# The second product of the 64-feature tail in QKV: two pieces on partitions 0 to 63 and 64 to 127

## The chip, the cores and the metric

The kernel runs on one core of one Trainium2 chip. The metric is the device time of one execution in microseconds (us). TensorE (PE, with its weight loads as PEld) multiplies, VectorE (DVE), ScalarE (ACT) and GpSimd (POOL) work elementwise, and SyncE (SP) issues most of the DMAs.

## What is computed

One transformer block with conditioning, for a batch of 2 sequences of 2048 rows with 576 features, 16 heads of 36 and a hidden width of 2304, all in float32:

```
mod = silu(c) @ ada_w.T + ada_b      # shift, scale, gate for attention and for the MLP; both gates through tanh
h   = rmsnorm(x, g1, 576) * (1 + scale_msa) + shift_msa
qkv = h @ qkv_w.T + qkv_b            # 1728 outputs: q, k, v of 16 heads
q, k = rmsnorm(q, qg, 36) * 36 ** -0.5, rmsnorm(k, kg, 36)
o   = softmax(q @ k.T) @ v
x   = x + gate_msa * (o @ proj_w.T + proj_b)
h2  = rmsnorm(x, g2, 576) * (1 + scale_mlp) + shift_mlp
x   = x + gate_mlp * (gelu(h2 @ fc1_w.T + fc1_b) @ fc2_w.T + fc2_b)
```

## The kernel before

Two phases follow each other: `qkv_phase` (modulation, norm, QKV product, norms of q and k, stores of q, k and v) and `main_phase` (attention, projection, MLP). The change lies in `qkv_phase`.

**The split in two parts.** A float32 value is held as a high part in the type float32r, and a low part, the rest. A product of weights w and activations a is made of three: w_hi with a_hi, w_lo with a_hi, w_hi with a_lo (function `passes`). The low part of the weights with the low part of the activations is left out.

**The 576 features** stand in KC = 5 chunks of 128 partitions: KF = 4 whole ones, and the last has TL = 64 features, the tail, which stands in it twice: partitions 0 to 63 and 64 to 127. The weights' last chunk holds the tail's rows twice, in w_hi as in w_lo. Of the activations, `h_hi[:, r, KF]` holds the tail's high part on partitions 0 to 63 and its low part on 64 to 127 (written there by `low`, L70, over the high part). So one product of w_hi with it over 128 partitions makes w_hi times high and w_hi times low at once, and the tail has two products instead of three. The second, w_lo with `h_hi`, runs over all 128 partitions too, and so adds w_lo times low.

**The work on TensorE.** The rows of x go in blocks of 512, alternating between the two sequences (r = 0, 1), eight blocks in all. A block has four tiles (t) of 128 rows. In a tile the 1728 outputs are four pieces of 432 columns, one PSUM bank each, and the tile runs in two halves (h): pieces 0 and 1, then 2 and 3. In a half the loop goes over the chunks k, the products n of a chunk, and the two pieces q; the stationary operand is a 128 x 128 piece of the activations, the moving one 128 x 432 of the weights. Each product brings its own weight load. That makes 4 x 3 + 2 = 14 pairs of products in a half, 28 products; `mm.then_inc(qkv_mm, 1)` is on the last. All tiles: 32 x 2 halves. After the second half TensorE transposes q and k of the tile before (`turn`, L568), for which it waits until VectorE has scaled them (`scale_done`, L464). In tile t = 1 the sums of squares and the spread of the norm for the next block stand in between.

**The other engines in a tile.** VectorE takes each half out of PSUM (`evac`, L479 and L481), sums the squares per head (L519), makes and applies the scale of the tile before (L457 to L464) and takes the low part of the transposed q and k (L470). ScalarE squares (L380), takes roots (L384) and the high part of the transposed (L390). In tile t = 2 it prepares the next block: `affine` of the five chunks (L309), then one copy of the whole block into `h_hi` (L326), for which GpSimd waits to make the low parts (L297, L70); `hlo_done` then lets TensorE start the next block. The first block is prepared chunk by chunk ahead of the loop: ScalarE's `affine` (L309) and copy (L371), VectorE's low parts (L69, L70), and ScalarE then splits the last two pieces of the weights (L349).

**In attention**, the values of the middle keys (L1396 and L1397) go into two column halves of the array: 64 columns of head A to PSUM partitions 0 to 63, 37 of head B to 64 to 100. They are float32 products, each of them two instructions in the trace; scores (L1385) and the other values (L1410) use all columns. In the setup, the modulation (L542) uses 64 partitions for the tail's product and 128 for the others.

The order of all this is the order of the code on each engine, with semaphores between the engines; no scheduler moves anything.

Of the kernel before, what the change touches and what calls it, by code (L numbers as in the profile page):

```python
# [9 lines left out]
F32R = mybir.dt.float32r  # L10
ACT = mybir.ActivationFunctionType
# [3 lines left out]
P = 128  # L15
# [3 lines left out]
KF = D // P  # L19
TL = D - KF * P  # L20
KC = KF + 1
DP = KC * P
BLK = 512
# [5 lines left out]
PIECE = 3 * D // 4  # L29
# [15 lines left out]
def wait(eng, sem, value):  # L45

    if isinstance(value, int) and value <= 0:
        return
    eng.wait_ge(sem, value)


def iterate(eng, count, body):

    body(0, True, False)
    with eng.Fori(1, count - 1) as it:
        body(it, False, False)
    body(count - 1, False, True)


def passes(k, w_hi, w_lo, a_hi, a_lo):  # L60


    return ((w_hi, a_hi), (w_lo, a_hi), (w_hi, a_lo)) if k < KF else ((w_hi, a_hi), (w_lo, a_hi))
# [51 lines left out]
def qkv_phase(nc, ctx, sb, ps, xT, cT, ada, adan, adab, wqkv, qkvb, pb, f1b, f2b, gains, qk_hi, qk_lo, v_s, m_s,  # L115
# [5 lines left out]
    with ExitStack() as st:  # L121
# [17 lines left out]
        tmp = sb(st, "tmp", [P, KC, BLK])  # L139
        rs = sb(st, "rs", [P, TPB, 2])  # L140
        h_hi = sb(st, "h_hi", [P, 2, KC, BLK], F32R)
        h_lo = sb(st, "h_lo", [P, 2, KF, BLK], F32R)
        sq_hi = sb(st, "sq_hi", [P, BLK], F32R)
        sq_lo = sb(st, "sq_lo", [P, BLK], F32R)
        stq = sb(st, "stq", [P, 2, 2 * D])
# [45 lines left out]
        with nc.Block() as block:  # L191
# [111 lines left out]
            def norm_act(act, i):  # L303
                act.wait_ge(ss_done, i + 1)
                wait(act, xr_done, i)
                act.activation(rs[:], RT, ACT.Sqrt).then_inc(nrm_done, 1)

            def affine(act, r, m):
                act.activation(tmp[:, m], tmp[:, m], ACT.Identity, bias=mod[:, SHIFT_MSA, m, r:r + 1],  # L309
                               scale=mod[:, SCALE_MSA, m, r:r + 1]).then_inc(aff_done, 1)  # L310

            def prep_act(act, i, r, part):

                if part == 0:
                    act.wait_ge(x_ld[r], 16 * (i // B + 1) if isinstance(i, int) else 8 * (i - r) + 16)
                    act.wait_ge(hlo_done, i)
                    act.activation(tmp[:], xb[:, r], ACT.Square).then_inc(sq_done, 1)
                elif part == 1:
                    norm_act(act, i)
                elif part == 2:  # L320
                    act.wait_ge(xr_done, i + 1)
                    for m in range(KC):
                        affine(act, r, m)
                    act.wait_ge(aff_done, KC * (i + 1))
                    wait(act, qkv_mm, 2 * TPB * (i - 1))
                    act.activation(h_hi[:, r], tmp[:], ACT.Copy).then_inc(hhi_done, 1)  # L326

            def reciprocal(dve, i):
# [16 lines left out]
            @block.scalar  # L345
            def _(act):
                def split_w(q):
                    act.wait_ge(w_ld[q], 16)
                    act.activation(w_hi[:, :, q * PIECE:(q + 1) * PIECE], raw[q], ACT.Copy).then_inc(whi_done, 1)  # L349

                act.wait_ge(c_ld, 16)
                act.activation(c_e[:], c_t[:], ACT.Exp, scale=-1.0).then_inc(c_exp, 1)
                act.wait_ge(c_silu, 1)
                act.activation(warm[:], c_e[:, 0, 0:1], ACT.Sqrt)
                act.wait_ge(cb_mm, 1)
                for b in range(B):
                    act.activation(c_b[:, b, 0:KF * P], ps[:, 6 + b, :], ACT.Copy).then_inc(cb_done, 1)
                act.activation(c_b[:, :, KF * P:D], CT, ACT.Copy).then_inc(cb_done, 1)

                act.wait_ge(x_ld[0], 16)  # L360
                for m in range(KC):
                    act.activation(tmp[:, m], xb[:, 0, m], ACT.Square).then_inc(sq0_done, 1)
                split_w(0)
                norm_act(act, 0)
                split_w(1)
                for m in range(KC):
                    act.wait_ge(xr0_done, m + 1) if m < KF else act.wait_ge(xr_done, 1)
                    act.wait_ge(mod_one, m + 1)
                    affine(act, 0, m)
                    act.wait_ge(aff_done, m + 1)  # L370
                    act.activation(h_hi[:, 0, m], tmp[:, m], ACT.Copy).then_inc(hhi0_done, 1)  # L371
                split_w(2)
                split_w(3)
                act.wait_ge(wlo_last, 1)

                def tile(i, t):
                    tt = TPB * i + t
                    act.wait_ge(evac_done, 2 * tt + 2)
                    wait(act, red_done, tt)
                    act.activation(sqb, stq[:, t % 2], ACT.Square).then_inc(sqt_done, 1)  # L380
                    if not (isinstance(tt, int) and tt == 0):
                        turned(tt - 1)
                    act.wait_ge(red_done, tt + 1)
                    act.activation(rt[:], ssb[:], ACT.Sqrt).then_inc(rt_done, 1)  # L384

                def turned(tt):

                    act.wait_ge(turn_mm, tt + 1)
                    wait(act, tq_dma, 32 * tt)
                    act.activation(tq_hi.rearrange("p c n -> p (c n)"), TP, ACT.Copy).then_inc(tqhi_done, 1)  # L390

                def body(it, first, last):
                    for r in range(B):
                        i = B * it + r
                        for t in range(TPB):
                            if t < 3 and not (last and r == 1):
                                prep_act(act, i + 1, 1 - r, t)
                            tile(i, t)
                iterate(act, NIT, body)
                turned(NTILES - 1)  # L400
                act.wait_ge(modn_add, 2 * NIT)
                for g in (GATE_MSA, GATE_MLP):
                    act.activation(mod[:, g], mod[:, g], ACT.Tanh).then_inc(tanh_done, 1)
# [132 lines left out]
            def _(pe):  # L536
                def modulate(s, m):

                    out = MOD1[m] if s else MOD0[:, m]
                    for k in range(KC):  # L540
                        rows = slice(0, P if k < KF else TL)
                        mm = pe.matmul(out, aw01[rows, s, k, m * P:(m + 1) * P], c_s[rows, k],  # L542
                                       start=k == 0, stop=k == KC - 1)
                    return mm
# [11 lines left out]
                def spread_norm(i):  # L556

                    pe.wait_ge(r_done, i + 1)
                    for t in range(TPB):
                        mm = pe.matmul(RB[:, t * P:(t + 1) * P], rs[:, t, 0:1].to_broadcast([P, P]), ident[:], start=True, stop=True)  # L560
                    mm.then_inc(rb_mm, 1)
# [11 lines left out]
                for b in range(B):  # L573
                    for k in range(KC):
                        rows = slice(0, P if k < KF else TL)
                        out = ps[:, 6 + b, k * P:(k + 1) * P] if k < KF else CT[:, b]
                        mm = pe.matmul(out, c_s[rows, k, b:b + 1].to_broadcast([P if k < KF else TL, P]),
                                       ident[rows, rows], start=True, stop=True)
                mm.then_inc(cb_mm, 1)
                pe.wait_ge(aw_ld[0], 16)  # L580
                for m in range(KC):
                    mm = modulate(0, m)
# [10 lines left out]
                def tile(i, r, t, first, last):  # L593
                    tt = TPB * i + t
                    cols = slice(t * P, (t + 1) * P)
                    for h in range(2):
                        if first and r == 0 and t == 0:
                            pe.wait_ge(wlo_done, h + 2)
                            if h == 1:
                                pe.wait_ge(wlo_last, 1)  # L600
                        else:
                            pe.wait_ge(evac_done, 2 * tt + h - 1)
                        for k in range(KC):
                            for n, (w, a) in enumerate(passes(k, w_hi, w_lo, h_hi, h_lo)):
                                for q in (2 * h, 2 * h + 1):
                                    mm = pe.matmul(ps[:, q, 0:PIECE], a[:, r, k, cols], w[:, k, q * PIECE:(q + 1) * PIECE],  # L606
                                                   start=k == 0 and n == 0, stop=k == KF and n == 1)
                        mm.then_inc(qkv_mm, 1)
                        if t == 1 and h == 0 and not (last and r == 1):
                            sum_squares(i + 1)  # L610
                        if t == 1 and h == 1 and not (last and r == 1):
                            spread_norm(i + 1)
                    if not (first and r == 0 and t == 0):
                        turn(tt - 1, t + 1)
# [973 lines left out]
```

## Time and profile before

| | us |
|---|---|
| median of 3 runs (2960.25 to 2960.90) | 2960.52 |
| profiled execution, whole | 2961.68 |
| its span, first to last instruction | 2959.8 |
| TensorE busy in the span | 2900.7 |
| QKV stage at full clock, 50.30 to 447.60 | 397.30 |
| TensorE busy in that stage | 393.36 |

Times in the views count from the start of the span. The timeline gives start, length, engine, line, operation, and what it works on: `128*128 128x432` is 128 rows by 128 columns of the array, and 128 partitions by 432 elements written. Like instructions in a row are merged, with their number (x2); the length is then that from the first's start to the last's end. Products are pipelined: the length of one (0.36 us for 432 columns) is longer than the distance of two starts, so starts are to be compared. What stands in square brackets is idle time of the engine before the instruction, and what is taken to have ended it.

### The profile page before, as it was taken

Reading aid. Unit: us, or ns where it says so; the run is one execution under the profiler, and the core shown is the slowest. Engines: PE = TensorE matmul, PEld = TensorE weight load, DVE = VectorE, ACT = ScalarE, POOL = GpSimd, SP = SyncE. Lnnn points to the kernel's source line nnn. Section 1 sums busy time; section 2 is a strip of 40 time slices with the busy share of each in tenths; the row PEclk is TensorE's granted clock in tenths of the full one; section 3 lists DMA queues with packets and bytes.
Section 4 is the critical chain, followed back from the end, with each engine's and each line's share of the span. In section 5 each row is a group of like instructions: output and inputs, shape, how many; then the busy total and the mean of one; then the engine's idle time right before and its main releaser. Section 6 shows DMA issues by size and latency. Waiting matters only on the chain.

```text
span 2959.8 us, 35431 instructions
## 1 busy us (share of the span) xinstructions
PE 2900.7 (98%) x13080; PEld 2194.8 (74%) x13080; DVE 1971.7 (67%) x2687; ACT 1581.8 (53%) x1926; POOL 220.1 (7%) x153
## 2 busy tenths in 40 slices
PE   8999996999999999999999999999999999999998
PEld 7999994666666666666666666688888888888886
DVE  5777775899888888888888887844343342424332
ACT  3333324677676676776776766634344343434342
POOL 3232301000000000000000000090000000000000
PEclk9999997999999999999999999999999999999999
DMA  5465545222222222322223223342222222322121
GB/s 211 150 194 160 177 142 157 63 82 76 75 83 76 74 72 75 86 77 79 79 62 86 73 76 95 116 139 89 72 85 72 80 77 91 102 77 88 41 68 45
DMA packets 238407, 282.85 MB, mean 96 GB/s; under 512 B 34912, under 2 KB 143968, under 8 KB 237344
## 3 DMA queue, kind: packets, MB, share of 16 engines
q1 hardware_dynamic: 232992, 270.18, 30.0%
q10 hardware_dynamic: 5248, 10.49, 1.0%
q8 instruction: 100, 1.64, 0.2%
q14 instruction: 67, 0.55, 0.1%
HBM read 195.66 MB, written 84.67 MB: 95 GB/s over the span
## 4 chain that ended last, share of the span: by engine, by line
PE 82%; DVE 1%; ACT 1%; SPq 0%; DMA 0%; issue 0%; POOL 0%; DVEq 0%; ACTq 0%; POOLq 0%
PE ps L1385 16%; PE ps L1410 16%; PE ps L1469 15%; PE ps L1452 15%; PE ps L1397 13%; PE ps L1428 4%; PE ps L1396 2%; ACT gated L1092 1%; DVE x L1267 0%; SPq L874 0%; DVE x L1271 0%; DVE x L1273 0%; DVE w_lo L1261 0%; DMA kT<-qk_hi_scratch 0%; POOL kT L1007 0%
## 5 line engine op out<-in xcount | busy, mean ns | idle before, releaser
L1039 ACT ACTIVATE p_r<-ps 128x1024 f32<-128x1024 f32 x512 | 491.9, 1024 | 423.6 <-PE ps L1385 423.6
L1216 DVE TENSOR_TENSOR p_lo<-p_r,p_hi 128x1024 fp32r<-128x1024 f32 x512 | 613.2, 1218 | 0.0
L1385 PE MATMUL ps<-qT,kT 110*128 110x512 f32 x2048 | 573.6, 397 | 21.2 <-DMA qT<-m_scratch 19.8
L1385 PEld LDWEIGHTS ps<-qT,kT 110*128 110x128 f32 x2048 | 382.8, 190 | 155.4 <-issue 51.4
L1039 ACT ACTIVATE prob<-ps 128x1024 f32<-128x1024 f32 x512 | 483.5, 1030 | 2.1 <-PE ps L1385 1.6
L1396 PE MATMUL ps<-prob,vp 128*64 128x512 f32 x1024 | 453.1, 595 | 0.0
L1397 PE MATMUL ps<-prob,vp 128*37 128x512 f32 x1024 | 451.7, 594 | 0.0
L1338 DVE TENSOR_TENSOR a_lo<-act,a_hi 128x512 fp32r<-128x512 f32 x144 | 102.7, 713 | 518.9 <-ACT a_hi L1082 518.9
L1210 DVE CAST p_hi<-p_r 128x1024 fp32r<-128x1024 f32 x512 | 350.1, 694 | 135.0 <-ACT p_r L1039 133.6
L1469 PE MATMUL ps<-a_hi,w 128*128 128x512 f32 x1296 | 415.6, 393 | 0.6 <-DVE a_lo L1338 0.6
L1410 PE MATMUL ps<-p_hi,vx 128*128 128x512 f32 x1024 | 404.1, 395 | 0.1
L1410 PE MATMUL ps<-p_lo,vx 128*128 128x512 f32 x1024 | 403.2, 394 | 0.0
L1080 ACT ACTIVATE act<-ps,f1b_t 128x512 f32<-128x512 f32 x144 | 99.2, 689 | 503.8 <-PE ps L1452 503.8
L1397 PEld LDWEIGHTS ps<-prob,vp 128*37 128x37 f32 x1024 | 111.5, 114 | 247.7 <-issue 247.7
L1452 PE MATMUL ps<-mh_hi,w_hi 128*128 128x512 f32 x720 | 282.2, 392 | 1.2 <-DVE w_lo L1261 1.2
L1469 PEld LDWEIGHTS ps<-a_hi,w 128*128 128x128 f32 x1296 | 243.3, 188 | 53.6 <-DVE a_lo L1338 1.0
L1469 PE MATMUL ps<-a_lo,w 128*128 128x512 f32 x720 | 280.6, 390 | 0.0
L1452 PE MATMUL ps<-mh_hi,w_lo 128*128 128x512 f32 x720 | 280.1, 389 | 0.0
L1410 PEld LDWEIGHTS ps<-p_hi,vx 128*128 128x128 f32 x1024 | 192.5, 188 | 45.6 <-issue 1.6
L1410 PEld LDWEIGHTS ps<-p_lo,vx 128*128 128x128 f32 x1024 | 193.6, 189 | 43.1
L1452 PE MATMUL ps<-mh_lo,w_hi 128*128 128x512 f32 x576 | 224.7, 390 | 0.0
L606 PE MATMUL ps<-w_hi,h_hi 128*128 128x432 f32 x640 | 182.2, 366 | 4.6 <-DVE h_hi L70 4.6
(165 smaller groups left out, 3612.5 us busy)
## 6 DMA issues: line engine op xcount, KB each, us to landing
w_raw<-w SPq DMA_DIRECT2D x144, 320.0 KB, 2.9
qk_hi_scratch<-aw SPq DMA_DIRECT2D x32, 576.0 KB, 3.1
qk_lo_scratch<-aw SPq DMA_DIRECT2D x32, 576.0 KB, 4.4
kT<-qk_hi_scratch SPq DMA_DIRECT2D x128, 144.0 KB
qT<-qk_hi_scratch SPq DMA_DIRECT2D x128, 144.0 KB
v_scratch<-stv SPq DMA_DIRECT2D x32, 512.0 KB, 2.6
vp<-v_scratch SPq DMA_DIRECT2D x16, 1024.0 KB, 9.1
xb<-xT SPq DMA_DIRECT2D x8, 1280.0 KB, 10.0
```

What stands on the lines that cost most here:

```text
L606: mm = pe.matmul(ps[:, q, 0:PIECE], a[:, r, k, cols], w[:, k, q * PIECE:(q + 1) * PIECE], start=k == 0 and n == 0, stop=k == KF and n == 1)
L1039: act.activation(out, ps[:, 2 * slot:2 * slot + 2, :].rearrange("p a b -> p (a b)"), ACT.Exp).then_inc(exp_done, 1)
L1210: dve.tensor_copy(p_hi[:, q % HIGHS], p_r[:, j]).then_inc(phi_done, 1)
L1216: dve.tensor_tensor(p_lo[:, j], p_r[:, j], f32(p_hi[:, q % HIGHS]), ALU.subtract).then_inc(plo_done, 1)
L1338: dve.tensor_tensor(a_lo[:, slot], act32[:, slot], f32(a_hi[:, slot]), ALU.subtract).then_inc(alo_done, 1)
L1385: mm = pe.matmul(ps[:, 2 * (entry % RING) + h, :], kT[r][:, h, kt * P:(kt + 1) * P], qT[:, u % 2, h], start=True, stop=True)
L1396: pe.matmul(OA[0:64], vp[r][:, kt, 0:64], prob[:, j, 0:BLK], start=False, stop=False)
L1397: pe.matmul(OBK[64:VW], vp[r][:, kt, 64:VW], prob[:, j, BLK:2 * BLK], start=False, stop=False).then_inc(fv_mm, 1)
L1410: mm = pe.matmul(out, vx[r][:, j, h], part[:, h * BLK:(h + 1) * BLK], start=j == 0 and n == 0, stop=j == NS - 1 and n == 1)
L1428: mm = pe.matmul(proj_bank(i, m), w[:, k, m * P:(m + 1) * P], a[:, k], start=k == 0 and n == 0, stop=k == KF and n == 1)
L1452: mm = pe.matmul(ps[:, 5 + slot, :], w[:, slot, c], a[:, i % 2, c], start=c == 0 and n == 0, stop=c == KF and n == 1)
L1469: mm = pe.matmul(ps[:, m, :], w, a[:, slot], start=k == 0 and n == 0, stop=k == FC - 1 and n == len(parts) - 1)
```

## The change

The second product of the tail (k = KF, n = 1) no longer runs over all 128 partitions. The even piece of a pair (q = 2h) takes partitions 0 to 63 of `w_lo` and `h_hi`, the tail's high part; the odd piece takes partitions 64 to 127 of `w_lo` and of a new buffer `h_tail`, which holds the tail's high part there. ScalarE writes `h_tail` from `tmp` with a copy of 64 x 512 just ahead of the copy into `h_hi`: once ahead of the loop for block 0, and once for each of the seven further blocks. The product of w_lo with the tail's low part is gone. The number of products stays.

```diff
+        h_tail = sb(st, "h_tail", [P, 2, BLK], F32R)
...
                     act.wait_ge(aff_done, KC * (i + 1))
                     wait(act, qkv_mm, 2 * TPB * (i - 1))
+                    act.activation(h_tail[TL:P, r], tmp[TL:P, KF], ACT.Copy)
                     act.activation(h_hi[:, r], tmp[:], ACT.Copy).then_inc(hhi_done, 1)
...
                     act.wait_ge(aff_done, m + 1)
+                    if m == KF:
+                        act.activation(h_tail[TL:P, 0], tmp[TL:P, KF], ACT.Copy)
                     act.activation(h_hi[:, 0, m], tmp[:, m], ACT.Copy).then_inc(hhi0_done, 1)
...
                                 for q in (2 * h, 2 * h + 1):
-                                    mm = pe.matmul(ps[:, q, 0:PIECE], a[:, r, k, cols], w[:, k, q * PIECE:(q + 1) * PIECE],
+                                    left, ps_of = a[:, r, k, cols], slice(0, P)
+                                    if k == KF and n == 1:
+                                        ps_of = slice(0, TL) if q == 2 * h else slice(TL, P)
+                                        left = a[0:TL, r, k, cols] if q == 2 * h else h_tail[TL:P, r, cols]
+                                    mm = pe.matmul(ps[:, q, 0:PIECE], left, w[ps_of, k, q * PIECE:(q + 1) * PIECE],
                                                    start=k == 0 and n == 0, stop=k == KF and n == 1)
                         mm.then_inc(qkv_mm, 1)
```

The order on TensorE at the end of a half tile, before (x2 are the two pieces; the last two rows begin the next half):

```order
L606 MATMUL ps<-w_hi,h_lo 128x432 x2
L606 MATMUL ps<-w_hi,h_hi 128x432 x2
L606 MATMUL ps<-w_lo,h_hi 128x432 x2
L606 MATMUL ps<-w_hi,h_hi 128x432 x2
L606 MATMUL ps<-w_lo,h_hi 128x432 x2
```

Both pieces of each product share their stationary operand. The same place now, on TensorE:

```order
L614 MATMUL ps<-w_hi,h_lo 128x432 x2
L614 MATMUL ps<-w_hi,h_hi 128x432 x2
L614 MATMUL ps<-w_lo,h_hi 128x432
L614 MATMUL ps<-w_lo,h_tail 128x432
L614 MATMUL ps<-w_hi,h_hi 128x432 x2
```

The place in the order is kept; the two pieces of the pair now have different stationary operands.

ScalarE ahead of the loop, the last two chunks of block 0 and the split of the third piece of the weights, before:

```order
L309 ACTIVATE tmp<-tmp,mod 128x512
L371 ACTIVATE h_hi<-tmp 128x512
L309 ACTIVATE tmp<-tmp,mod 128x512
L371 ACTIVATE h_hi<-tmp 128x512
L349 ACTIVATE w_hi<-aw 128x5x432
```

Each chunk has one `affine` and one copy. The same place now, on ScalarE:

```order
L310 ACTIVATE tmp<-tmp,mod 128x512
L375 ACTIVATE h_hi<-tmp 128x512
L310 ACTIVATE tmp<-tmp,mod 128x512
L374 ACTIVATE h_tail<-tmp 64x512
L375 ACTIVATE h_hi<-tmp 128x512
L351 ACTIVATE w_hi<-aw 128x5x432
```

One copy is added, between the last `affine` and the copy that VectorE's last low part waits for.

## Rows read from the trace of the kernel before

**Rows 1.** The page's engines: busy us, share of the span, instructions.

```profile
PE 2900.7 (98%) x13080; PEld 2194.8 (74%) x13080; DVE 1971.7 (67%) x2687; ACT 1581.8 (53%) x1926; POOL 220.1 (7%) x153
```

**Rows 2.** Table of stretches, QKV at full clock: length, busy us and instructions, clock.

```profile
50.30:447.60 397.30, 393.36 (x2160) 373.94 (x2160) 295.61 (x423) 132.98 (x148) 105.70 (x57) 1.00 0.49 158
```

**Rows 3.** Timeline of PE, middle of QKV: start us, length us, what.

```profile
205.93 0.56 PE L606 MATMUL ps<-w_hi,h_lo 128*128 128x432 f32 x2
206.32 0.56 PE L606 MATMUL ps<-w_hi,h_hi 128*128 128x432 f32 x2
```

**Rows 4.** List of waits, QKV at full clock: total us, times, longest us.

```profile
PE ps L568 <- DVE stq L464: 3.8, 7, 1.0
```

**Rows 5.** Timeline of PE in attention, into column halves and back.

```profile
515.81 1.07 PE L1385 MATMUL ps<-qT,kT 110*128 110x512 f32 x4
516.50 0.39 PE L1385 MATMUL ps<-qT,kT 110*128 110x512 f32 x1
516.81 0.64 PE L1396 MATMUL ps<-prob,vp 128*64 128x512 f32 x1
516.82 1.05 PE L1397 MATMUL ps<-prob,vp 128*37 128x512 f32 x2
517.29 0.59 PE L1396 MATMUL ps<-prob,vp 128*64 128x512 f32 x1
523.30 0.59 PE L1396 MATMUL ps<-prob,vp 128*64 128x512 f32 x1
523.82 0.50 PE L1385 MATMUL ps<-qT,kT 110*128 110x512 f32 x1
524.16 0.40 PE L1385 MATMUL ps<-qT,kT 110*128 110x512 f32 x1
```

**Rows 6.** Timeline of PEld at the same place.

```profile
516.27 0.19 PEld L1385 LDWEIGHTS ps<-qT,kT 110*128 110x128 f32 x1
516.81 0.13 PEld L1396 LDWEIGHTS ps<-prob,vp 128*64 128x64 f32 x1 [0.35 <-ACT p_r L1039]
```

**Rows 7.** Line L542 in the setup: ns min/median/max, forms; then its timeline, PE.

```profile
L542 PEld LDWEIGHTS ps<-c_s,aw x100: 285/333/335, 9.6 to 39.4; 128*128 128x128 f32 x80, 64*128 64x128 f32 x20
10.87 0.56 PE L542 MATMUL ps<-c_s,aw 128*128 128x2 f32 x2
11.08 0.35 PE L542 MATMUL ps<-c_s,aw 128*128 128x2 f32 x1
11.36 0.37 PE L542 MATMUL ps<-c_s,aw 64*128 64x2 f32 x1
```

**Rows 8.** Timeline of DVE and PE in the last tile of block 0.

```profile
92.52 0.74 DVE L479 TENSOR_TENSOR stq<-ps,bias 128x576 f32<-128x576 f32 x1
94.79 0.56 PE L606 MATMUL ps<-w_lo,h_hi 128*128 128x432 f32 x2
95.82 1.20 PE L568 MATMUL ps<-ident,stq 128*128 128x128 f32 x9 [0.47 <-DVE stq L464]
```

**Rows 9.** Timeline of ACT, DVE and PE at the start of QKV.

```profile
43.00 0.63 ACT L371 ACTIVATE h_hi<-tmp 128x512 fp32r<-128x512 f32 x1
43.54 1.99 ACT L349 ACTIVATE w_hi<-aw 128x2160 fp32r<-128x2160 f32 x1
43.66 0.69 DVE L70 TENSOR_TENSOR h_hi<-tmp,h_hi 64x512 fp32r<-64x512 f32 x1 [0.67 <-ACT h_hi L371]
44.41 1.09 PE L606 MATMUL ps<-w_hi,h_hi 128*128 128x432 f32 x2 [4.62 <-DVE h_hi L70]
```

**Rows 10.** Timeline of ACT, POOL and PE, preparing block 1.

```profile
81.90 2.34 ACT L326 ACTIVATE h_hi<-tmp 128x2560 fp32r<-128x2560 f32 x1
84.54 1.17 ACT L380 ACTIVATE w_raw<-stq 128x1152 f32<-128x1152 f32 x1 [0.30 <-DVE stv L481]
89.02 1.69 POOL L70 TENSOR_TENSOR h_hi<-tmp,h_hi 64x512 fp32r<-64x512 f32 x1
96.78 0.64 PE L606 MATMUL ps<-w_hi,h_hi 128*128 128x432 f32 x2
```

## What I expected, written before the change was run

> **What bounds the kernel now.** Read the engine shares first: TensorE holds 98% of the span and no other engine comes near it [rows 1]. The change lies in the QKV stage alone, so the next view is the table of that stretch: of 397.30 us the array is busy 393.36 at the full granted clock, VectorE 295.61, ScalarE 132.98 [rows 2]. What the array gains or loses there moves the end one for one, except where it waits already. The timeline of the array shows pairs of products of 432 columns starting 0.39 us apart [rows 3]; call one product's slot 0.197. There are 14 pairs in each of 64 half tiles, and the last of each is changed: 64 pairs. The list of waits names the one place where the array stands: seven times the transposes wait for VectorE's scaling, 3.8 us in all by the ends of the products [rows 4].
>
> **Part 1: what two products side by side save.** Before, the second product of the tail is two slots with 128 rows each, 0.39 us. After, each product takes 64 rows, the even piece the upper half of the array and the odd piece the lower, with results in two different banks. No pair of row halves stands in this trace, but pairs of column halves do: in attention, L1396 and L1397 start 0.01 us apart (516.81 and 516.82) and the pairs follow each other at (523.30 - 517.29) / 14 = 0.43 us [rows 5], with both halves of the array at work. I take it that row halves run together as column halves do. Then the pair costs one slot and the 0.01 us of skew, and saves 0.197 - 0.01 = 0.19 us. This is the gain that the change can have, 64 x 0.19 = 12.2 us if nothing else happened.
>
> **Part 2: what going into halves and back costs.** The same rows show the price. Whole-array products of L1385 follow each other at (1.07 - 0.39) / 3 = 0.23 us; the first half-array product comes 0.31 after the last of them (0.08 too late); the second comes 0.48 after the first instead of 0.43 (0.05); the next whole product comes 0.52 after the last half product (0.09), and the one behind it 0.34 later instead of 0.23 (0.11) [rows 5]. Together 0.33 us for one trip. The weight loads say why: inside a stream the weights of the next product go in under the running one, but at 516.81 the weight load and the product of L1396 start together (the exponential p_r named there is none that L1396 reads), and at 523.82 the first whole product is 0.50 long instead of 0.39 [rows 5, 6]. The array is first emptied, then the weights are loaded in the open. Here the halves' weights have 128 columns instead of 64, and loads of those two widths take 0.19 and 0.13 us [rows 6]; add 0.06. A trip costs 0.39.
>
> The Trainium skill, page "TensorEngine Tiling (Array Packing)", section Key Properties, says that changing the tiling mode, and not only the tile, drains the engine. The trace agrees, with the 0.31 and 0.52 us above. By that page's section on theoretical speedup (contraction of at most 64: up to twice as fast) alone, with no drain counted, the sum would be the 12.2 us of gain of Part 1.
>
> The row-wise split itself has one row, in the setup: the modulation product goes from 128 to 64 rows, and there the start follows 0.28 us after the one before, where 0.21 is the rule (10.87, 11.08, 11.36) [rows 7]. So the emptying is no peculiarity of columns. Those products have two columns, and their weight loads take 0.33 us against 0.19 later [rows 6, 7], so these are rows of a slower array than that of the stage. They are bound by weight loads, so an open load costs little extra; they bound the trip from below at 2 x 0.07 = 0.14 us. I take 0.39, since the attention rows have the clock, the type of stream and the hidden loads of the stage that is changed. One pair is then one trip less one saved slot: 0.39 - 0.19 = +0.20 us, and 64 of them 12.8 us.
>
> **Part 3: what the waits swallow.** In the last tile of a block, second half, the last product pair starts at 94.79 and the transposes at 95.82, where two slots (0.39) would do: 0.64 us of waiting for VectorE's scaling, L464 [rows 8]. Is VectorE late by itself, or would it move with the array? Its evacuation of the first half starts at 92.52 without a wait before it; that half was done 14 pairs (5.5 us) before 95.18, at 89.7. So VectorE is late by itself, and the two pairs of that tile cost nothing: 2 x 0.20 = 0.40 fits into 0.64. Seven such waits [rows 4] take up 7 x 0.40 = 2.8 us, less than the 3.8 us there are. That leaves 50 pairs, +10.0 us.
>
> **Part 4: the copies of the tail.** ScalarE gets eight more copies of 64 x 512. The first lies in the open: the array's start at 44.41 waits for VectorE's last subtraction (43.66), which waits for ScalarE's last copy of h_hi (43.00), and the new copy goes in ahead of that one. A copy of 128 x 512 holds ScalarE for 43.54 - 43.00 = 0.54 us [rows 9], and no row has a ScalarE copy of 64 partitions: between half of it and all, and I take all. So +0.5 us; the splits of the third and fourth weight pieces queue behind it on ScalarE and move by the same, with the array. The other seven come ahead of the copy of the whole block (81.90, 2.34 us). GpSimd's h_lo, which waits for that, ends with L70 at 89.02 + 1.69 = 90.71, and the array wants it at 96.78 [rows 10]: 6 us of cover for 0.5. On ScalarE itself the square of the next tile (84.54) stands behind it, with 0.30 us idle before it; the two pairs of that tile push VectorE's evacuation, for which the square waits, by 0.40 more. Cover 0.70 against 0.54: nothing. If the pairs cost nothing, 0.24 each time would come through to the seven waits, 1.7 us. No DMA is added or moved, and the SP and GpSimd queues keep their order.
>
> **The sum.** +12.8 - 2.8 + 0.5 = +10.5 us. The profiled execution took 2961.68 us (span 2959.8 and 1.9 around it), 1.16 over the median of the runs shown, 2960.52. On the profiled one's own time it comes to 2972.2, on the median 2971.0. I forecast 2971. Its own range: trips from 0.34 (column halves' weights as they are) to 0.44 move a pair between 0.15 and 0.25, the sum between 50 x 0.15 + 0.5 = 8 and 50 x 0.25 + 0.5 = 13: 2968 to 2974, and one more on both sides, since the first products are slow (1.09 us for two at 44.41, 0.56 for two later [rows 3, 9]) and no row tells how long they stay so after a later start.
>
> **Rivals.**
>
> *Packing without a price* (not slower, in fact faster). The array might take 64-row weights under a running 128-row product when both are row-wise, so that Part 2 vanishes and 64 x 0.19 = 12.2 us are saved. Of these the seven waits give back 7 x 0.38 = 2.7 (they grow as the array comes earlier) and the uncovered copies up to 1.7, and the start costs 0.5: -7.3 to -9.0, 2951.5 to 2953. It decides as soon as the trip costs less than a slot. Against it speak the 0.28 at 11.36 and the weights that start only then [rows 7]. The Trainium skill's page "TensorE: Matmul & The Clock Gate", section Part 3, has row tiles starting some 4 ns apart and a gain from them; the gain is that of this rival, and the trace has the skew (0.01) but also the drain.
>
> *A cheap trip.* The row-wise trip costs as little as the setup rows say, 0.14, up to half way to 0.39: a pair between -0.05 and +0.08, the sum between -2 and +4.5: 2958.5 to 2965, with some 2962 in the middle. For it: the only row-wise rows. Against: those hide the load.
>
> *The halves do not run together* (the change does not do what it says). Two slots stay, and the trip is paid on top: 64 x 0.39 = 25 us, of which the waits now take all their 3.8, plus 0.5: +21.7, 2982. Against it: the 0.01 us between the column halves [rows 5].
>
> **How the numbers follow.** Forecast 74%, cheap trip 10%, halves not together 8%, packing without a price 8%. The range 2961 to 2976 holds the forecast's own and half of the cheap trip; outside lie 2982, the 2952 and the lower half of the cheap trip, about two in ten. What a measurement of this kernel can tell from no change is 0.2%, 5.9 us: up to 2966.4. Faster 0.09 (the free packing and a sliver), same 0.14 (the cheap trip and the lowest edge of the forecast), slower 0.77.
>
> **What would show it.** In the timeline of the changed kernel, in the middle of the stage: the two products of the tail start about 0.01 us apart, 0.28 or more after the last whole product, their weight loads start with them, and the next whole product follows some 0.27 or more after them with its weight load in the open, so that from the last product ahead of the pair to the second one behind it 0.4 us are lost over a steady stream. The stage lasts some 10 us longer, the seven waits of L568 for VectorE shrink from 3.8 to about 1 us, the array starts at about 44.9, and attention and all later stages keep their length. The forecast is wrong if the weight loads of the halves start under the running product, or if the starts of the two halves lie a whole slot apart.

## The result

The changed kernel takes 2972.1 us (median of 7 runs) against 2960.9 us for the kernel before beside it (7 runs): ratio 1.0033, interval 1.0023 to 1.0042, so 11.2 us more. Forecast were 10.5 more. The profiled execution has a span of 2970.4 us, 10.6 more than before, and the last matmuls of QKV start at 456.87 instead of 447.34.

### The profile after

The page's line of the engines, which answers to [rows 1]:

```profile
PE 2909.8 (98%) x13080; PEld 2178.3 (73%) x13080; DVE 1973.4 (66%) x2687; ACT 1587.8 (53%) x1934; POOL 220.3 (7%) x153
```

TensorE is busy for 9.1 us more, and its weight loads for 16.5 us less: the two loads of a pair lie over each other, which is 64 x 0.18 = 11.5 us of that.

The timeline of PE in the middle of QKV, over one trip into row halves and back with a whole product behind it; then PEld at the same place. They answer to [rows 5] and [rows 6]:

```profile
207.32 0.56 PE L614 MATMUL ps<-w_hi,h_hi 128*128 128x432 f32 x2
207.81 0.46 PE L614 MATMUL ps<-w_lo,h_hi 64*128 64x432 f32 x1
207.81 0.46 PE L614 MATMUL ps<-w_lo,h_tail 64*128 64x432 f32 x1
208.21 0.66 PE L614 MATMUL ps<-w_hi,h_hi 128*128 128x432 f32 x2
208.70 0.36 PE L614 MATMUL ps<-w_lo,h_hi 128*128 128x432 f32 x1
```

```profile
207.81 0.18 PEld L614 LDWEIGHTS ps<-w_lo,h_hi 64*128 64x128 f32 x1 [0.29 <-issue]
207.81 0.18 PEld L614 LDWEIGHTS ps<-w_lo,h_tail 64*128 64x128 f32 x1
208.20 0.30 PEld L614 LDWEIGHTS ps<-w_hi,h_hi 128*128 128x128 f32 x2 [0.21 <-issue]
```

The two halves start together (3 ns apart by the unrounded starts, in 63 pairs), both 0.29 after the last whole product (mean of 63 by the unrounded starts; the row of 207.32 holds two), and their weight loads start with them. I read this as in Part 2: the array is emptied first. The next whole product comes 0.39 later, again with its load in the open, and the one behind it is late by 0.1 more. From 207.32 to 208.70 it takes 1.38 us where three steady pairs of [rows 3] take 3 x 0.39 = 1.18: +0.20, the forecast to the digit.

Where the transposes follow, after and before:

```profile
212.99 0.55 PE L614 MATMUL ps<-w_hi,h_hi 128*128 128x432 f32 x2
...
213.86 1.20 PE L572 MATMUL ps<-ident,stq 128*128 128x128 f32 x9
214.82 0.44 PE L614 MATMUL ps<-w_hi,h_hi 128*128 128x432 f32 x1
```

```profile
208.68 0.56 PE L606 MATMUL ps<-w_hi,h_hi 128*128 128x432 f32 x2
...
209.47 1.14 PE L568 MATMUL ps<-ident,stq 128*128 128x128 f32 x9
210.37 0.44 PE L606 MATMUL ps<-w_hi,h_hi 128*128 128x432 f32 x1
```

From the pair ahead to the first product of the next tile: 214.82 - 212.99 = 1.83 against 210.37 - 208.68 = 1.69, so only +0.14 or 0.15 (unrounded 0.147). The transposes have a small step (0.11), and less is lost behind the pair: the second transpose starts 0.165 after the first instead of 0.109, the second whole product 0.298 instead of 0.196 (medians).

The list of waits of the stage, [rows 4] after:

```profile
PE ps L572 <- DVE stq L468: 3.9, 7, 0.9
```

The seven waits have not shrunk to about 1 us: 3.9 stands where 3.8 stood.

The start, [rows 9] after, on ACT and PE:

```profile
43.48 0.63 ACT L374 ACTIVATE h_tail<-tmp 64x512 fp32r<-64x512 f32 x1
44.12 0.63 ACT L375 ACTIVATE h_hi<-tmp 128x512 fp32r<-128x512 f32 x1
44.65 1.99 ACT L351 ACTIVATE w_hi<-aw 128x2160 fp32r<-128x2160 f32 x1
53.98 0.44 PE L614 MATMUL ps<-w_hi,h_hi 128*128 128x432 f32 x1 [1.17 <-DVE w_lo L452]
```

The copy holds ScalarE for 0.64 us, not less than the 0.53 of the 128 x 512 copy behind it (44.12 to 44.65), though it has half the partitions. Both the array's start and the split of the last weight piece move by it: from the first `affine` to the array's first product it is 8.35 to 8.36 us in the five kernels with this copy, 7.71 to 7.72 in the five without. The second half tile cannot start before that split is done (wait of 1.17 at 53.98).

### The profile page after: what moved, and what is told of

The parts are those of the page before. It is cut to its first block, busy times and chain, and to the rows that moved or that the text cites. A ratio compares the mean times of both kernels' runs of the same rounds, so it can differ in the third digit from the quotient of the medians.

```text
span 2970.4 us, 35439 instructions
## 1 busy us (share of the span) xinstructions
PE 2909.8 (98%) x13080; PEld 2178.3 (73%) x13080; DVE 1973.4 (66%) x2687; ACT 1587.8 (53%) x1934; POOL 220.3 (7%) x153
## 4 chain that ended last, share of the span: by engine, by line
PE 81%; DVE 1%; ACT 1%; SPq 0%; DMA 0%; issue 0%; POOL 0%; DVEq 0%; ACTq 0%; POOLq 0%
PE ps L1393 16%; PE ps L1418 16%; PE ps L1477 15%; PE ps L1460 15%; PE ps L1405 13%; PE ps L1436 4%; PE ps L1404 2%; ACT gated L1100 1%; DVE x L1275 0%; SPq L882 0%; DVE x L1279 0%; DVE x L1281 0%; DVE w_lo L1269 0%; DMA kT<-qk_hi_scratch 0%; POOL kT L1015 0%
```

## The experiments

The stage is measured from here on between two starts, the first product of the second half tile and the last QKV product; the first half tile is left out because it ends in that wait for the split. The waits are given by the list (ends of products) and start to start, as the gap ahead of the transposes less the normal gap. The edits shown are against the changed kernel, that of e8 against the kernel before.

| kernel | from | to | stage | waits by the list | start to start | whole time against before |
|---|---|---|---|---|---|---|
| before | 52.83 | 447.34 | 394.5 | 3.8 | 4.9 | |
| changed | 53.98 | 456.87 | 402.9 | 3.9 | 4.4 | 1.0033 [1.0023, 1.0042] |
| e1_copies_only | 53.84 | 452.71 | 398.9 | 8.4 | 9.6 | 1.0017 [1.0008, 1.0026] |
| e2_no_copies | 52.88 | 452.22 | 399.3 | 0.6 | 0.8 | 1.0016 [1.0006, 1.0025] |
| e3_same_half | 52.91 | 465.17 | 412.3 | none | 0 | 1.0060 [1.0044, 1.0075] |
| e4_pair_twice | 53.72 | 466.08 | 412.4 | none | 0 | 1.0068 [1.0053, 1.0084] |
| e5_one_trip | 54.07 | 453.32 | 399.3 | 8.4 | 9.5 | 1.0019 [1.0010, 1.0029] |
| e6_free_copy | 52.70 | 451.98 | 399.3 | 0.3 | 0.4 | 1.0014 [1.0005, 1.0023] |
| e7_one_trip_free | 52.58 | 447.89 | 395.3 | 4.0 | 5.2 | 1.0003 [0.9994, 1.0012] |
| e8_dots_moved | 53.14 | 443.21 | 390.1 | none | 0.2 | 0.9984 [0.9975, 0.9993] |

The theory (T) is that of the prediction for the array, a trip of 0.39 us that saves one slot of 0.19, with one addition for the waits: the copies hold GpSimd back, and GpSimd holds VectorE.

### e1_copies_only: the copies without the pairs

```diff
-                                    left, ps_of = a[:, r, k, cols], slice(0, P)
...
+                                    mm = pe.matmul(ps[:, q, 0:PIECE], a[:, r, k, cols], w[:, k, q * PIECE:(q + 1) * PIECE],
```

> The buffer and the eight copies of the tail stay, the products are those of the kernel before (128 rows; nothing reads h_tail). Theory T: the copies cost 0.64 us at the start, and in each of seven blocks they hold GpSimd's h_lo back, which then lies longer over VectorE's work in the last tile. The seven waits of the transposes for VectorE grow from 4.9 us together (start to start) to 7.0 to 9.4, the stage from the second half tile on from 394.5 to 396.6 to 399 us, the whole time by 2.7 to 5.1 us. Rival W (as predicted): the seven copies are covered, the waits stay at 4.9, the whole time grows by 0.6 us.

The stage lasts 4.4 us longer, and all of it is in the waits (9.6 against 4.9); the whole time is 2968.1 against 2963.1 us, +5.1. Rival W, the prediction's own Part 4, falls. How the copy gets there is seen on ACT, POOL and DVE of e1 while block 1 is prepared (compare [rows 10]):

```profile
82.89 0.63 ACT L327 ACTIVATE h_tail<-tmp 64x512 fp32r<-64x512 f32 x1
83.53 2.35 ACT L328 ACTIVATE h_hi<-tmp 128x2560 fp32r<-128x2560 f32 x1
85.79 1.14 ACT L384 ACTIVATE w_raw<-stq 128x1152 f32<-128x1152 f32 x1
85.96 4.63 POOL L298 TENSOR_TENSOR h_lo<-tmp,h_hi 128x2048 fp32r<-128x2048 f32 x1 [21.61 <-ACT h_hi L328]
84.38 0.76 DVE L483 TENSOR_TENSOR stq<-ps,bias 128x576 f32<-128x576 f32 x1 [2.03 <-PE ps L610]
88.23 2.97 DVE L497 CUSTOM_DVE_ANT_0 w_raw<-aw,c_b 128x576 f32<-128x576 f32 x1
```

and in the kernel before:

```profile
84.31 4.62 POOL L297 TENSOR_TENSOR h_lo<-tmp,h_hi 128x2048 fp32r<-128x2048 f32 x1 [20.97 <-ACT h_hi L326]
83.38 0.76 DVE L479 TENSOR_TENSOR stq<-ps,bias 128x576 f32<-128x576 f32 x1 [2.02 <-PE ps L606]
87.01 2.55 DVE L493 CUSTOM_DVE_ANT_0 w_raw<-aw,c_b 128x576 f32<-128x576 f32 x1
89.60 1.72 DVE L493 CUSTOM_DVE_ANT_0 w_raw<-aw,c_b 128x576 f32<-128x576 f32 x1
```

GpSimd's h_lo starts 1.58 us after VectorE's evacuation of that tile (84.38), not 0.93 (83.38). VectorE's first product for the modulation (L497, L493 before) runs beside it in both kernels: it lasts 2.97 instead of 2.55 us, and each time it ends 0.6 us after h_lo does (85.96 + 4.63 = 90.59 and 91.20; 84.31 + 4.62 = 88.93 and 89.56). Over before, changed, e1, e2 and e6 there are 35 such products, and each ends 0.61 to 0.63 us after its h_lo. So it is h_lo's end that sets the product's end. The second product (89.60) meets GpSimd's next instruction, L70 of [rows 10]: it lasts 1.72 us in both kernels and ends 0.61 us after it (91.32 and 90.71). The square on ScalarE starts 0.28 us behind the end of the evacuation instead of 0.03, since the block's copy holds ScalarE until then. 0.42 from the product and 0.25 from the square are 0.67 us a block, and the waits grow by (9.6 - 4.9) / 7 = 0.67.

The Trainium skill, page "SBUF — State Buffer", section Who interferes with whom, has VectorE and GpSimd share a port pair, calls it an exclusive lock, and says that a VectorE instruction with two inputs in SBUF contends with a GpSimd instruction that reads SBUF. The fixed 0.6 us behind h_lo agree with that.

### e2_no_copies: the pairs without the copies

```diff
-        h_tail = sb(st, "h_tail", [P, 2, BLK], F32R)
...
-                                        left = a[0:TL, r, k, cols] if q == 2 * h else h_tail[TL:P, r, cols]
+                                        left = a[0:TL, r, k, cols] if q == 2 * h else a[TL:P, r, k, cols]
```

> The pairs in row halves without the copies: the odd piece reads what stands on partitions 64 to 127 of h_hi, the tail's low part, so its product of w_lo with the high part is left out. Theory T: with the copies gone the waits do swallow what the pairs of the last tile cost: from 4.9 us in the kernel before to about 2.5; the stage from the second half tile on lasts 400.5 to 401.5 us (402.9 with the copies), the array starts as in the kernel before, the whole time grows by 6 to 8 us over the kernel before. If the copies were not what kept the waits long: waits at 4.4, stage 402.9, whole time 8 to 10 us over.

(The copies into `h_tail` go with the buffer.) The stage lasts 399.3 us, 4.8 more than before, and the list has one wait left. Expected were 400.5 to 401.5. The whole time is 2967.1 against 2963.1 us, +4.0, less than the 6 to 8 that were expected: the waits give up 4.1 us, not 2.4. The list of waits and the VectorE product in e2:

```profile
PE ps L568 <- DVE stq L464: 0.6, 1, 0.6
84.77 4.62 POOL L297 TENSOR_TENSOR h_lo<-tmp,h_hi 128x2048 fp32r<-128x2048 f32 x1 [21.39 <-ACT h_hi L326]
84.18 0.76 DVE L479 TENSOR_TENSOR stq<-ps,bias 128x576 f32<-128x576 f32 x1 [2.37 <-PE ps L610]
87.81 2.20 DVE L493 CUSTOM_DVE_ANT_0 w_raw<-aw,c_b 128x576 f32<-128x576 f32 x1
```

Without copies the pairs push VectorE's evacuation by 0.80 us against the kernel before (84.18, 83.38), but GpSimd's h_lo only by 0.46 (84.77, 84.31). So h_lo starts 0.59 after the evacuation instead of 0.93, and the product behind h_lo lasts 2.20 instead of 2.55. The pairs shorten the waits twice: by the 0.35 us by which the array comes later in the last tile, and by 0.35 of shorter work on VectorE. The stages of e1 and e2 grow by 4.4 + 4.8 = 9.2 us together, that of the changed kernel by 8.4.

### e3_same_half: both pieces on partitions 0 to 63

```diff
-                                        ps_of = slice(0, TL) if q == 2 * h else slice(TL, P)
-                                        left = a[0:TL, r, k, cols] if q == 2 * h else h_tail[TL:P, r, cols]
+                                        ps_of = slice(0, TL)
+                                        left = a[0:TL, r, k, cols]
```

> Both pieces of a pair take partitions 0 to 63, so that they cannot run side by side; the copies stay, unread. Theory T (the gain in the pair is one slot, since the halves run together): the second product starts about 0.19 us after the first, not 0.003; 62 pairs at 0.19 us are 11.8, less up to 2.7 in the waits: stage 412 to 415 us, whole time 20 to 23 us over the kernel before. Rival (the halves did not gain anything by running together): stage and time as in the changed kernel, +11.

The stage lasts 412.3 us, as expected, and no wait is left. The whole time is 17.4 us over the kernel before, not 20 to 23: that range was counted from the 11 us of the changed kernel, and of these 2.2 lie outside the stage in the profiled executions (1.15 ahead of it, 1.06 behind). In e3 the parts outside come to +0.08 and -0.55, since its first `affine` starts early, at 36.11, and its attention and later stages ran shorter. The pair, with the second product by itself in the second row:

```profile
209.19 0.56 PE L614 MATMUL ps<-w_hi,h_hi 128*128 128x432 f32 x2
209.67 0.66 PE L614 MATMUL ps<-w_lo,h_hi 64*128 64x432 f32 x2
209.97 0.36 PE L614 MATMUL ps<-w_lo,h_hi 64*128 64x432 f32 x1
210.26 0.66 PE L614 MATMUL ps<-w_hi,h_hi 128*128 128x432 f32 x2
```

The second product starts 0.30 after the first, and not 0.19 as expected; but the next whole one follows 0.29 after it instead of 0.39. The first start stands at its weight load in the open, 0.11 ahead of the stream, so 0.30 is that and one slot. From the last whole product to the next it is 0.88 against 0.69 us in the changed kernel (unrounded 0.883 and 0.687, medians): one slot of 0.196. The halves do run together, and that is what they save.

### e4_pair_twice: two pairs in one trip

```diff
+                            both = passes(k, w_hi, w_lo, h_hi, h_lo)
-                            for n, (w, a) in enumerate(passes(k, w_hi, w_lo, h_hi, h_lo)):
+                            for n, (w, a) in enumerate(both if k < KF else both + both[1:]):
...
-                                    if k == KF and n == 1:
+                                    if k == KF and n >= 1:
...
```

> The pair in row halves is issued twice in a row in each half tile (the tail's w_lo product is added twice). Theory T (the price is the trip into halves and back, not the products): the second pair costs one slot, about 0.19 us, without another drain: 62 x 0.19 = 11.8, less up to 2.7 in the waits: stage 412 to 415 us, whole time 20 to 23 us over the kernel before. Rival R (each product in a row half carries the price): another 0.39 us a pair, stage 424 to 427 us, whole time 32 to 36 us over.

```profile
210.03 0.56 PE L615 MATMUL ps<-w_hi,h_hi 128*128 128x432 f32 x2
210.52 0.47 PE L615 MATMUL ps<-w_lo,h_hi 64*128 64x432 f32 x1
210.52 0.46 PE L615 MATMUL ps<-w_lo,h_tail 64*128 64x432 f32 x1
210.82 0.36 PE L615 MATMUL ps<-w_lo,h_hi 64*128 64x432 f32 x1
210.82 0.36 PE L615 MATMUL ps<-w_lo,h_tail 64*128 64x432 f32 x1
211.11 0.67 PE L615 MATMUL ps<-w_hi,h_hi 128*128 128x432 f32 x2
```

The second pair comes without a drain: again 0.30 behind the first start and 0.29 ahead of the next whole product, 0.20 us for two more products. The stage is 412.4 us, the whole time 20.0 over the kernel before, the lower edge of what was expected. Rival R (32 to 36 us over) falls: the price is the trip's.

### e5_one_trip: both halves' pairs in one trip

```diff
+                        steps = [(k, n, w, a) for k in range(KC)
+                                 for n, (w, a) in enumerate(passes(k, w_hi, w_lo, h_hi, h_lo))]
+                        if h == 1:
+                            steps = steps[-1:] + steps[:-1]
...
-                        if t == 1 and h == 0 and not (last and r == 1):
+                            if t == 1 and h == 1 and s == 0 and not (last and r == 1):
                                 sum_squares(i + 1)
```

> The second half of a tile begins with its tail pair instead of ending with it, so that both pairs of a tile lie in one trip into row halves and back; copies as in the changed kernel. Theory T (a trip costs 0.39 us whatever lies in it, each pair saves 0.19): 32 trips instead of 64 bring the pairs to nothing; what is left is the copies, as in e1: stage from the second half tile on 398 to 400 us, waits together 8.5 to 10 us, whole time 4 to 6 us over the kernel before. Rival R (the price is each pair's): stage 402 to 405.

```profile
206.38 0.55 PE L617 MATMUL ps<-w_hi,h_hi 128*128 128x432 f32 x2
206.86 0.46 PE L617 MATMUL ps<-w_lo,h_hi 64*128 64x432 f32 x1
206.87 0.47 PE L617 MATMUL ps<-w_lo,h_tail 64*128 64x432 f32 x1
207.17 0.35 PE L617 MATMUL ps<-w_lo,h_hi 64*128 64x432 f32 x1
207.18 0.35 PE L617 MATMUL ps<-w_lo,h_tail 64*128 64x432 f32 x1
207.46 0.67 PE L617 MATMUL ps<-w_hi,h_hi 128*128 128x432 f32 x2
207.96 0.35 PE L617 MATMUL ps<-w_lo,h_hi 128*128 128x432 f32 x1
```

The sums of squares of tile t = 1 have moved behind the second pair, so that they do not stand inside the trip. From 206.38 to 207.96 it is 1.58 us, where four steady pairs take 1.57: a trip with two pairs in it costs what it saves. The stage is that of the copies alone (399.3 against 398.9 in e1), the waits are 9.5, the whole time 5.7 us over.

### e6_free_copy: the copy where ScalarE is idle

```diff
+                    act.wait_ge(c_one, i + 1)
...
-                    act.activation(h_tail[TL:P, r], tmp[TL:P, KF], ACT.Copy)
...
-                    if m == KF:
-                        act.activation(h_tail[TL:P, 0], tmp[TL:P, KF], ACT.Copy)
...
                 split_w(3)
+                act.activation(h_tail[TL:P, 0], tmp[TL:P, KF], ACT.Copy).then_inc(c_one, 1)
...
+                            if t == 3 and not (last and r == 1):
+                                act.activation(h_tail[TL:P, 1 - r], tmp[TL:P, KF], ACT.Copy).then_inc(c_one, 1)
                             tile(i, t)
...
+                            pe.wait_ge(c_one, i + 2)
```

> Pairs as in the changed kernel; the copy of the tail is moved to where ScalarE is idle (the start of the last tile of the block, and behind the splits of the weights for block 0). Theory T: as the pairs alone (e2): stage 399 to 400 us, waits below 1.5 us, array's start not later than in the kernel before, whole time 3 to 5 us over it. If the copies cost by their being there at all: stage 402 to 404.

Stage 399.3 us, waits 0.4, whole time 4.4 us over: as e2, with the computation whole. The copies cost by their place ahead of the block's copy and not by being there.

### e7_one_trip_free: e5 and e6 together

> One trip a tile and the copies in ScalarE's idle time. Theory T: both prices are gone, and what is saved goes into the trip: stage 394 to 395.5 us, waits 4 to 6 us, whole time within 1.5 us of the kernel before.

Stage 395.3, waits 5.2, whole time 1.5 us over, interval 0.9994 to 1.0012: no change. With both prices taken away, packing still comes to nothing here, since the two slots that a trip with two pairs saves are what the trip costs.

### e8_dots_moved: the kernel before, with VectorE's products moved

e1 and e2 say that the waits of the kernel before come from VectorE's two products beside h_lo. So they are moved away from there, with the change left out:

```diff
-                DOTS = ((0,), (), (1, 2), (3, 4))
+                DOTS = ((0, 1), (2,), (), (3, 4))
```

> The kernel before, with the two products of VectorE for the modulation (L493) that lie in the third tile of a block moved to the first and the second, away from GpSimd's h_lo. If it is these that hold VectorE and so make the transposes of the last tile wait: waits from 4.9 to below 1 us, stage 389.5 to 391 us, whole time 3.5 to 5 us under the kernel before. If they only show the wait and something else makes it: waits 3 us or more, time as before.

The list has no such wait left, the stage is 4.4 us shorter than before, and the whole time is 2958.2 against 2961.8 us, ratio 0.9984, interval 0.9975 to 0.9993. This is a little shorter than the kernel before, and so shorter than the changed one. What was moved now takes 0.75 us where it does not meet GpSimd (DVE in e8):

```profile
74.42 0.75 DVE L493 CUSTOM_DVE_ANT_0 w_raw<-aw,c_b 128x576 f32<-128x576 f32 x1
```

The two products would take 1.5 us even without GpSimd beside them, more than any of the seven waits of the kernel before (0.4 to 1.2 us). So e8 shows that these products make the waits, and not how much of that is GpSimd's part; what GpSimd adds is read from their lengths, 2.55 and 1.72 against 0.75.

## Why the prediction was right, and where it was not

The forecast was slower by 10.5 us (2971.0); measured are 11.2 (2972.1), 10.6 by the spans. The mechanism of Parts 1 and 2 held: the halves run together, the array is emptied on the way in and out (read from the late starts and the loads), weights are loaded in the open, and the trip costs more than the slot it saves. But that the sum came so close is in part luck, as terms were mis-sized in opposite directions (the pairs' cost 1.9 us too high, the waits' relief 2.3 us too high):

| step | forecast | measured |
|---|---|---|
| one pair, whole products or norm products behind it (39 of 62) | +0.20 | +0.19 to +0.20 |
| one pair, transposes behind it (23 of 62) | +0.20 | +0.147 |
| all pairs | +12.8 | +10.9 |
| pair of the first half tile | +0.20 | 0, in the wait for the split |
| seven waits (Part 3), pairs alone | -2.8 | -4.1 (e2) |
| seven copies in the loop (Part 4) | 0 | +4.4 (e1) |
| waits, both | -2.8 | -0.5 |
| copy at the start | +0.5 | +0.64 |

**Part 2**, the entry and exit taken from column halves at full clock, was right to 0.01 us where whole products follow. The step that failed in it is that all exits are alike: transposes have a shorter step, so there is less to lose. 23 x 0.05 = 1.2 us too many. The setup rows (0.14 a trip) would have misled, as they were bound by loads.

**Part 3** was right in kind: VectorE is late by itself in the last tile, and the pairs there cost nothing. It was too small, because it counted only the array's own delay. It also set 7 x 0.40, counted from start to start, against 3.8 by the ends of the products; from start to start there were 4.9.

**Part 4** is the step that failed. It set the copy against ScalarE's 0.30 us and the pairs' push, and against the 6 us that the array leaves GpSimd. Both covers are there. It did not ask who else works beside h_lo: VectorE's product, which ends 0.6 us behind it, so that what moves h_lo against VectorE moves VectorE's chain, for which the array waits. In the changed kernel this chain, from the evacuation at 85.28 to the end of the scale, is 0.3 us longer than before, and eats what the later array would have saved (POOL, DVE and PE of the changed kernel):

```profile
86.51 4.63 POOL L298 TENSOR_TENSOR h_lo<-tmp,h_hi 128x2048 fp32r<-128x2048 f32 x1 [22.02 <-ACT h_hi L328]
85.28 0.76 DVE L483 TENSOR_TENSOR stq<-ps,bias 128x576 f32<-128x576 f32 x1 [2.37 <-PE ps L614]
88.91 2.84 DVE L497 CUSTOM_DVE_ANT_0 w_raw<-aw,c_b 128x576 f32<-128x576 f32 x1
96.61 1.36 DVE L468 TENSOR_TENSOR stq<-stq,rt 128x1152 f32<-128x1152 f32 x1
98.02 0.55 PE L572 MATMUL ps<-ident,stq 128*128 128x128 f32 x3 [0.49 <-DVE stq L468]
```

The product lasts 2.84 us here, between e1's 2.97 and e2's 2.20. The 1.7 us that Part 4 named for copies without cover should have been 4.4.

**What the sum did not have.** 10.9 - 0.5 + 0.6 = 11.0 stands against 10.6 by the spans. The rest is small terms of both signs. The stage grew by 8.4 instead of 10.9 - 0.5 = 10.4: whole products inside it follow each other at 195.7 ns instead of 196.5, 1512 of them, which is -1.2, and -0.8 is left without a name. The first `affine` starts at 37.17 instead of 36.69, +0.5, before anything that was changed; in e2 and e6 the array starts at 44.45 and 44.26, so this varies from run to run. And the clock of the array rises later in attention. Its table of stretches from the first score to the rise, before and after:

```profile
478.56:487.20 8.64, 7.21 (x16) 5.01 (x17) 5.05 (x9) 5.94 (x7) 0.00 (x0) 0.50 0.85 235
487.96:499.40 11.44, 10.31 (x23) 7.48 (x24) 7.76 (x11) 8.46 (x9) 0.00 (x0) 0.50 0.73 239
```

The granted clock is 0.50 (the lower level, 1.2 GHz) for 8.6 us before and for 11.4 after. From the first score to the start of the last product it takes 2470.4 us instead of 2469.2, 1.2 more. In the other kernels this part lasts between 2468.5 and 2471.4 us with the same code, so nothing shows that it is the change's.

**The rivals.** Packing without a price fell with the open loads. The cheap trip fell with 0.29 and 0.39 in the same rows. That the halves do not run together fell with the common start, and e3 has its price: 412.3 us of stage.

Not tried: a kernel with the copies in their place and VectorE's products moved as in e8, which would show the copies' cost through h_lo apart from the late square.

## What to carry to other kernels

Packing products of half the rows pays by the trip: here two pairs of 432 columns behind each other in one trip came out even (e5, e7), and by the same sum it takes more to win, which no run tried. Count how many fit between two changes before writing it. Added copies of 0.6 us on an engine with idle time can still cost as much as the packing itself (+5.1 us in e1, +4.0 in e2), if they stand ahead of what another engine waits for; put them where their engine idles. And when a stall is to swallow something, ask what makes the stall: here it was two VectorE products beside a GpSimd instruction, and moving them away (e8) saved 3.5 us, where no packing that was run saved any.

## What the runs showed of the hardware that was not expected

- A weight load for 64 rows of the same row half goes in under the running product of that half: in e3 and e4 the second product or pair is one slot behind the first stream (0.30 from the first start, of which 0.11 is the first one's open load). In these runs only the change between whole array and halves stops that.
- VectorE's product of two SBUF operands, 0.75 us long by itself, ended 0.61 to 0.63 us after GpSimd's h_lo in all 35 cases, whether it began 2.3 or 3.0 us after h_lo's start: this fits a product that waits for GpSimd's end, and not one that runs slower beside it.
- The steady step of whole products was 195.7 ns in the kernels with one pair side by side at the end of each half tile (changed, e2, e6) and 196.4 to 196.7 in the others. No run tells why.
